# GNN with edge sorting on one core: indirect scatters in bunches, and gathers that wait for an earlier group

## The chip, the core and the metric

The kernel runs on one core of a Trainium2 chip. The metric is the device time of one execution in microseconds (us). The engines are TensorE (PE, with PEld for its weight loads), VectorE (DVE), ScalarE (ACT), GpSimd (POOL) and SyncE (SP), which here only starts DMAs and waits. Device times of this kernel are given as the median over runs; the profile comes from one execution.

## What is computed

The reference applies two layers to 6250 nodes of 256 features, with 200000 edges (`src`, `dst`, `edge_weight`; the edges come sorted by `dst`). Cut to what matters:

```
xn = layernorm(x)
x = x + gnn0(xn, src, dst) + mix0(xn)      # gnn0: softmax over a node's edges, then a weighted sum of rows
x = x + ffn0(layernorm(x))                 # the best-scored half of the nodes
xn = layernorm(x)
x = x + gnn1(xn, edge_weight, src, dst) + mix1(xn)
x = x + ffn1(x)                            # eight experts, two for each row

gnn0: w = sum(q[s] * k[d]) / 5;  alpha = softmax of w over the edges with the same d
      out = segment_sum(alpha * x[s], d)
gnn1: out = segment_sum((x @ W)[edge_col] * edge_val, edge_row) + b   # edge_row = src, edge_col = dst
```

`mix0` and `mix1` are linear attention with a small MLP. In both layers the GNN needs, for each edge, one row of a table, and adds the rows of a node.

## The kernel before, in words

`gps_kernel` walks through stages, each a block of programs for the five engines that ends when all of them have ended: a head that counts the edges and works out positions for a second order of the edges (`sort_edges`, from line 257), the dense part of the first layer (`first_layer`, 662), the walk over the edges for the first GNN (`edge_softmax`, 1837), routing and first FFN, the dense part of the second layer (`second_layer`, 1009), the walk for the second GNN (`edge_sums`, 2057), routing and second FFN.

**The scatters.** The second GNN runs over the edges in another order than the first. The records (three words: 12 bytes an edge) are copied into that order in DRAM by POOL's indirect DMAs: each takes 128 records from 128 partitions of an on-chip buffer and writes each to its own row of `records`. `SLOT` = 17 of them make a *half*: the buffers `slot_rec` and `slot_pos` have two halves, filled and emptied in turn. `class Turns` (523) is this work: a *turn* is both halves. One instance runs in the head (one turn), one in `first_layer` (`mv`, 18 turns), one in `second_layer` (27 turns): 46 turns, 92 halves, 1564 scatters. They run on POOL beside the dense stages' work on the other engines. SP's part (`sp`, 533 to 547) waits until the scatters of a half have landed (`sent[h]`, line 539; each scatter adds 16), then loads new records and positions into it (540, 541), which raises `filled[h]`. SP's loops in the two dense layers run some turns, then wait for positions that PE and DVE still compute, and go on; so the scatters come in several streams. POOL's part (550) waits for `filled[h]` (554), does a `settle` (555; lines 72 to 75), starts the 17 scatters (557), and at the end waits for all of them (561). A `settle` waits until the last settle has ended and then adds one cell to itself:

```python
def settle(pool, cell, settled, before):
    pool.wait_ge(settled, before)
    pool.tensor_tensor(cell, cell, cell, ALU.add).then_inc(settled, 1)
```

**The gathers.** `edge_walk` (1740) gives the two GNN stages their common part: the 200000 edges in 391 groups of 512 (`SUB` = 4 gathers of 128 rows), through a ring of 8 groups (`RING`). SP loads the records of group g (`load_records`, 1767) and then waits for the landing of the gathers of group g - 4 (`LAG`), which it reports in `arrived`. POOL, for each group, waits for the records (1787), reads from a table how far the use of the ring must have come and waits for that (1790, 1791), does a settle (1792), and starts the four gathers (1794), which raise `got[s]`, s being the place in the ring. The ACT, PE and DVE programs of the two stages (PE lines 1896 to 1923, and 2098) consume the rows and add them up. The two walks together have 782 groups and 3128 gathers. `near(t, s, n)` is the pair (round, place) of the group n steps away.

Nothing else sets the order on POOL: within a stage its program runs in the order written.

Of the kernel before, what the change touches and what calls it, by code (L numbers as in the profile page):

```python
# [28 lines left out]
SUB = 4  # L29
# [11 lines left out]
HH = P // HD  # L41
LN_EPS, ATT_EPS = 1e-5, 1e-6
TOPK = N // 2 - 1
SLOT = 17
BIG = 1e30
HEAD_COLS = 170
HEAD_TURNS = 1
# [24 lines left out]
# [4 lines that stand above are left out]
# [25 lines left out]
def gps_kernel(nc, A, out):  # L101
# [3 lines left out]
    def sem(name):  # L105

        held = nc.semaphore(name)
        phase_sems.append((held, held.__enter__()))
        return phase_sems[-1][1]

    def pool_dma_sem(name):

        return ctx.enter_context(nc.semaphore(name))
# [11 lines left out]
    def sb(c, name, shape, dt=F32):  # L125
        return c.enter_context(nc.sbuf_tensor(name, shape, dt))
# [16 lines left out]
    rec_d = [nc.dram_tensor(f"records{i}", [EP, RW], F32).ap() for i in range(2)]  # L143

    with ctx:
# [7 lines left out]
        cell = sb(ctx, "cell", [1, 1], I32)  # L153
        slot_pos = sb(ctx, "slot_pos", [P, 2, SLOT], I32)
        slot_rec = sb(ctx, "slot_rec", [P, 2, SLOT, RW])
        sent = [pool_dma_sem(f"sent{h}") for h in range(2)]
        sent_unsorted = [pool_dma_sem(f"sent_unsorted{h}") for h in range(2)]

        step_blk = [sb(ctx, f"step_blk{i}", [1, NS], I32) for i in range(2)]
# [97 lines left out]
        def sort_edges():  # L257

            names = ("dst", "src")
            with ExitStack() as c:  # L260
# [205 lines left out]

                turns = EC // (2 * SLOT)
                mv = Mover("unsorted", 0, 0, turns, sent_unsorted, 0)
# [15 lines left out]
        class Mover:  # L484
# [11 lines left out]
            def sp(self, sp):  # L496
                m = SLOT
                if self.turns:
                    with loop(sp, self.turns) as k:
                        for h in range(2):  # L500
                            cols = bass.ds(k * (2 * m) + (self.at + h * m), m)
                            sp.wait_ge(self.sent[h], k * (16 * m) + self.before)
                            sp.dma_start(slot_rec[:, h, 0:m, :], spill_rec[self.which][:, cols, :]).then_inc(self.filled[h], 16)
                            sp.dma_start(slot_pos[:, h, 0:m], spill_pos[self.which][:, cols]).then_inc(self.filled[h], 16)

            def pool(self, pool):
                m = SLOT
                if self.turns:
# [14 lines left out]
        class Turns:  # L523


            def __init__(self, name, turns):
                self.at, self.turns = moved[0], turns
                self.filled = [sem(f"{name}_filled{h}") for h in range(2)]
                self.settled = sem(name + "_settled")
                moved[0] += 2 * SLOT * turns  # L530

            def sp(self, sp, first, n):

                def turn(i):
                    for h in range(2):
                        at = self.at + first * 2 * SLOT + h * SLOT
                        cols = bass.ds(i * (2 * SLOT) + at, SLOT)
                        if not (isinstance(i, int) and self.at + first == 0):
                            sp.wait_ge(sent[h], i * (16 * SLOT) + 8 * (self.at + first * 2 * SLOT))
                        sp.dma_start(slot_rec[:, h, :, :], spill_rec[1][:, cols, :]).then_inc(self.filled[h], 16)  # L540
                        sp.dma_start(slot_pos[:, h, :], spill_pos[1][:, cols]).then_inc(self.filled[h], 16)

                if self.at + first == 0:
                    turn(0)
                    first, n = 1, n - 1
                if n:
                    with loop(sp, n) as i:
                        turn(i)

            def pool(self, pool):  # L550

                with loop(pool, self.turns) as i:
                    for h in range(2):
                        pool.wait_ge(self.filled[h], i * 32 + 32)
                        settle(pool, cell[0:1, 0:1], self.settled, i * 2 + h)
                        for j in range(SLOT):
                            pool.indirect_dma_start(  # L557
                                out=rec_d[1], out_offset=bass.IndirectOffsetOnAxis(ap=slot_pos[:, h, j:j + 1], axis=0),
                                in_=slot_rec[:, h, j, :], in_offset=None).then_inc(sent[h], 16)
                for h in range(2):  # L560
                    pool.wait_ge(sent[h], 8 * (self.at + 2 * SLOT * self.turns))

        class Rsqrt:

# [1175 lines left out]
        def edge_walk(name, which, table, width, rec_t, rec_free):  # L1740

            T = NG // RING
            rec_g = XN[:, :, :].rearrange("p b d -> p (b d)")[:, NB * D - RING * SUB * RW:NB * D].rearrange(
                "p (r s w) -> p r s w", r=RING, s=SUB)
            rows_t = XN[:, :, :].rearrange("p b d -> p (b d)")[:, 0:RING * SUB * width].rearrange(
                "p (r s w) -> p r s w", r=RING, s=SUB)
            rec_v = rec_d[which].rearrange("(g p s) w -> g p (s w)", p=P, s=SUB)  # L1750
            group_ready = [sem(f"{name}_group{s}") for s in range(RING)]
            rec_ready = [sem(f"{name}_rec{s}") for s in range(RING)]
            got = [pool_dma_sem(f"{name}_got{s}") for s in range(RING)]
            arrived, used, settled = (sem(f"{name}_{x}") for x in ("arrived", "used", "settled"))

            def each_group(eng, body):

                for s in range(RING):
                    body(0, s)
                with loop(eng, T - 1) as u:  # L1760
                    for s in range(RING):
                        body(u + 1, s)
                for s in range(NG - T * RING):
                    body(T, s)

            def load_records(eng, g, dst, ready):
                eng.dma_start(dst.rearrange("p s w -> p (s w)"),
                              rec_v[bass.ds(g, 1), :, :].rearrange("g p w -> (g p) w")).then_inc(ready, 16)

            def sp_part(sp):  # L1770

                def arrive(t, s):
                    sp.wait_ge(got[s], t * (16 * SUB) + 16 * SUB)
                    sp.sem_inc(arrived, 1)

                def body(t, s):
                    load_records(sp, t * RING + s, rec_g[:, s, :, :], group_ready[s])
                    if near(t, s, -LAG):
                        arrive(*near(t, s, -LAG))

                each_group(sp, body)
                for g in range(NG - LAG, NG):
                    arrive(g // RING, g % RING)

            def pool_part(pool):
                def body(t, s):
                    pool.wait_ge(group_ready[s], t * 16 + 16)
                    if not (isinstance(t, int) and t == 0):

                        n = pool.value_load(first_step[which][0:1, bass.ds((t - 1) * RING + s + 1, 1)], min_val=1, max_val=NS)  # L1790
                        pool.wait_ge(used, n)
                    settle(pool, cell[0:1, 0:1], settled, t * RING + s)
                    for j in range(SUB):
                        pool.indirect_dma_start(out=rows_t[:, s, j, :], out_offset=None, in_=table,  # L1794
                                                in_offset=bass.IndirectOffsetOnAxis(ap=rec_g[:, s, j, 1:2].bitcast(I32), axis=0)).then_inc(got[s], 16)

                each_group(pool, body)

            def group_of(eng, x):
                return eng.value_load(step_grp[which][0:1, bass.ds(x, 1)], min_val=0, max_val=NG - 1)  # L1800

            def step_records(act, t, s):

                g = group_of(act, step(t, s))
                act.wait_ge(rec_free[s], t)
                load_records(act, g, rec_t[:, s, :, :], rec_ready[s])

            def slot_of(g):
                return bass.ds(g % RING, 1)

            return rows_t, rec_ready, arrived, used, sp_part, pool_part, group_of, step_records, slot_of
# [12 lines left out]
        def step(t, s):  # L1824
            return t * RING + s

        def near(t, s, n):

            if isinstance(t, int) and not 0 <= t * RING + s + n < NS:
                return None  # L1830
            return t + (s + n) // RING, (s + n) % RING
# [540 lines left out]
```

## Time and profile before

| | us |
|---|---|
| median of three runs | 9424.36 |
| all three | 9391.0, 9424.36, 9424.58 |
| the profiled execution, its own time | 9412.99 |
| its span, first to last instruction | 9411.3 |
| mean granted TensorE clock | 0.771 |
| busy: PE, DVE, ACT, POOL | 5291.4, 3690.6, 1981.7, 4703.3 |

The time around the span is 1.7 us. Busy time counts the instructions of an engine, not its waits; the shares of an engine differ from stage to stage, so the page's 40 slices and tables over chosen windows say more than the totals. In a list of groups, "idle" is the time that the engine stood before these instructions, with what ended it; "issue" is time in which the profile shows nothing that the engine waited for. A granted clock of 1.0 is 2.4 GHz, 0.5 is 1.2 GHz. In windows, a stretch is given as start:end in us from the span's start.

### The profile page before, as it was taken

How to read it: one execution, taken by the hardware profiler on the slowest of the kernel's cores; microseconds unless marked ns; L12 is line 12 of the kernel's file. 1: busy time of each engine (PE TensorE's matmuls, PEld its weight loads, DVE VectorE, ACT ScalarE, POOL GpSimd, SP SyncE). 2: the span in 40 equal slices, each digit the busy share in tenths (PEclk: the TensorE clock that was granted, in tenths of full speed). 3: DMA queues.
4: the chain of work that ended last, by engine and by line, in shares of the span. 5: the costliest groups of instructions: out<-in, count | busy, mean ns of one | idle time of the engine just before them, and what ended most of it. 6: DMA issues, size and time to landing. Idle time of an engine off the chain costs nothing. (4 is left out here: it accounts for less than half of the span.)

```text
span 9411.3 us, 116831 instructions
## 1 busy us (share of the span) xinstructions
PE 5291.4 (56%) x22154; PEld 3879.4 (41%) x22155; DVE 3690.6 (39%) x14368; ACT 1981.7 (21%) x4706; POOL 4703.3 (50%) x5589
## 2 busy tenths in 40 slices
PE   0431176777777777876063461189454444444489
PEld 0320154555455555554052350078333333333367
DVE  6340154444444455556142240046333333333345
ACT  6110043333333333333021120023000000000034
POOL 3476501555555555554726327600566666666600
PEclk9765587888888888887576685599777777777789
DMA  2100000333333333332000000000233333333300
GB/s 77 30 4 3 5 1 23 89 87 84 82 85 81 76 82 83 80 77 78 3 1 3 2 19 5 5 7 1 70 91 90 92 91 91 90 90 91 91 27 18
DMA packets 505061, 495.27 MB, mean 53 GB/s; under 512 B 374732, under 2 KB 401877, under 8 KB 504149
## 3 DMA queue, kind: packets, MB, share of 16 engines
q0 software_dynamic: 200192, 432.72, 16.9%
q1 hardware_dynamic: 154712, 33.52, 2.0%
q10 hardware_dynamic: 150013, 27.32, 1.7%
q8 instruction: 65, 1.06, 0.0%
q14 instruction: 79, 0.65, 0.0%
HBM read 462.90 MB, written 30.23 MB: 52 GB/s over the span
## 5 line engine op out<-in xcount | busy, mean ns | idle before, releaser
L1794 POOL DMA_INDIRECT XN<-table,XN x3128 | 2988.5, 955 | 992.5 <-issue 939.5
L557 POOL DMA_INDIRECT records<-slot_rec,slot_pos x1564 | 1536.9, 983 | 594.1 <-issue 594.1
L2098 PE MATMUL gcn_psE<-XN,gcn_pE 128*125 x3520 | 1119.2, 483 | 1219.7 <-DVE gcn_pE L2114 968.1
L75 POOL TENSOR_TENSOR cell<-cell 1x1 int32<-1x1 int32 x874 | 163.6, 187 | 2660.4 <-DMA XN<-records 970.6
L2098 PEld LDWEIGHTS gcn_psE<-XN,gcn_pE 128*125 128x125 f32 x3520 | 826.1, 243 | 1512.8 <-issue 1351.9
L1923 PE MATMUL gat_psE<-XN,gat_pE 128*125 x3520 | 1047.8, 449 | 246.9 <-issue 166.5
L1923 PEld LDWEIGHTS gat_psE<-XN,gat_pE 128*125 128x125 f32 x3520 | 742.2, 222 | 391.5 <-issue 270.8
L2126 DVE TENSOR_TENSOR X<-X,gcn_psE 125x256 f32 x440 | 184.4, 419 | 1539.7 <-remote 1067.9
L1907 PE MATMUL gat_psS<-XN,gat_kTs 25*125 25x512 f32 x880 | 575.5, 737 | 208.7 <-ACT XN L1952 184.1
L2114 DVE TENSOR_SCALAR gcn_pE<-iota_n,gcn_lk,gcn_rec 128x125 f32<-128x125 f32 x1760 | 501.2, 362 | 16.0
L2180 ACT ACT_TABLE_LOAD x1 | 1.3, 1283 | 2345.4 <-PEq L117 2345.4
L2002 DVE TENSOR_SCALAR gat_pen<-gat_psB,iota_p 125x512 f32<-125x512 bf16 x440 | 328.7, 747 | 252.1 <-remote 216.3
L1976 ACT ACTIVATE gat_pE<-gat_psP 128x500 f32<-128x500 f32 x440 | 256.6, 583 | 671.5 <-PE gat_psP L1914 376.7
L1914 PE MATMUL gat_psP<-ident,XN 125*128 125x125 f32 x1760 | 295.0, 294 | 172.5 <-ACT gat_sc L1972 120.2
L1158 PE MATMUL b_bank<-room,b_wf 128*128 128x250 f32 x800 | 197.3, 401 | 277.2 <-issue 174.8
L1914 PEld LDWEIGHTS gat_psP<-ident,XN 125*128 125x128 f32 x1760 | 236.7, 155 | 258.6 <-ACT gat_sc L1972 137.5
L1896 PEld LDWEIGHTS gat_psA<-ident,XN 128*25 128x25 f32 x1760 | 160.7, 112 | 439.9 <-issue 392.6
L1896 PE MATMUL gat_psA<-ident,XN 128*25 128x128 f32 x1760 | 311.2, 306 | 29.2 <-ACT XN L1961 24.2
L1189 PE MATMUL b_bank<-b_wkv,room 128*125 128x256 f32 x400 | 111.3, 440 | 372.9 <-issue 369.6
L745 PE MATMUL a_bank<-room 128*125 128x256 f32 x200 | 74.2, 534 | 428.9 <-issue 367.8
L1971 ACT ACTIVATE XN<-XN,gat_nm 125x512 f32<-125x512 f32 x440 | 311.1, 707 | 14.1 <-issue 14.1
L2014 DVE CUSTOM_DVE_ANT_0 XN<-gat_psS,gat_pen 125x512 f32<-125x512 f32 x440 | 304.4, 692 | 0.0
(453 smaller groups left out, 8282.6 us busy)
## 6 DMA issues: line engine op xcount, KB each, us to landing
XN<-table,XN POOLq DMA_INDIRECT x3128
records<-slot_rec,slot_pos POOLq DMA_INDIRECT x1564
XN<-records SPq DMA_DIRECT2D x782, 6.0 KB
gat_rec<-records ACTq DMA_DIRECT2D x440, 6.0 KB
gcn_rec<-records ACTq DMA_DIRECT2D x440, 6.0 KB
table<-XN ACTq DMA_DIRECT2D x5, 1250.0 KB
table<-room ACTq DMA_DIRECT2D x25, 250.0 KB
out_x<-X SPq DMA_DIRECT2D x25, 250.0 KB
```

Of the source, the lines that this page charges most:

```text
L557: pool.indirect_dma_start(out=rec_d[1], out_offset=bass.IndirectOffsetOnAxis(ap=slot_pos[:, h, j:j + 1], axis=0), in_=slot_rec[:, h, j, :] ...
L1794: pool.indirect_dma_start(out=rows_t[:, s, j, :], out_offset=None, in_=table, in_offset=bass.IndirectOffsetOnAxis(ap=rec_g[:, s, j, 1:2].b ...
L1896: pe.transpose(psA[0:SMALL, j * P:(j + 1) * P], q_rows[:, s % 2, j * SMALL:(j + 1) * SMALL], ident[:, :])
L1907: pe.matmul(psS[d][0:B, :], kTs[:, d, :], qT[:, d, :], start=True, stop=True).then_inc(s_mm, 1)
L1914: last = pe.transpose(psP[:, j * B:(j + 1) * B], pT[:, d, j * P:(j + 1) * P], ident[0:B, 0:B])
L1923: last = pe.matmul(psE[d][0:B, 0:D], pE[:, d, j * B:(j + 1) * B], rows_t[:, slot_of(g), j, 0:D].rearrange("p a w -> p (a w)"), start=(j == ...
L1971: act.activation(pT[:, d, :], S[:, d, :], ACT.Exp, bias=nm[:, d:d + 1], scale=SC, accum_out=rs[:, d:d + 1])
L1976: act.activation(pE[:, d, :], psP[:, 0:SUB * B], ACT.Copy).then_inc(p_done, 1)
L2002: dve.tensor_scalar(pen[:, d, :], psB[0:B, :], iota_p[0:B, 0:1], -BIG, ALU.not_equal, ALU.mult).then_inc(pen_done, 1)
L2014: st(dve.tensor_tensor_reduce(out=S[:, d, :], in0=psS[d][0:B, :], in1=pen[:, d, :], scale=1.0, scalar=-BIG, op0=ALU.add, op1=ALU.max, accu ...
L2098: last = pe.matmul(psE[d][0:B, 0:D], pE[:, d, j, :], rows_t[:, slot_of(g), j, :].rearrange("p a w -> p (a w)"), start=(j == 0), stop=(j == ...
L2114: last = dve.tensor_scalar(pE[:, d, j, :], iota_n[:, :], lk[:, d, j:j + 1], rec_t[:, s, j, 2:3], ALU.is_equal, ALU.mult)
```

## The change

The 17 scatters of a half become bunches of 4, 4, 4 and 5. Each bunch has a semaphore of its own (per half), is preceded by a settle of its own, and waits until the bunch before last has landed (of the same half, or of the other one). SP waits for all four bunches before it reloads a half. In the gathers POOL also waits, before the settle of a group, for the landing of the group two before.

```diff
-SLOT = 17
+BUNCH = (4, 4, 4, 5)
+SLOT = sum(BUNCH)
...
-        sent = [pool_dma_sem(f"sent{h}") for h in range(2)]
+        sent = [[pool_dma_sem(f"sent{h}_{b}") for b in range(len(BUNCH))] for h in range(2)]
...
-                        if not (isinstance(i, int) and self.at + first == 0):
-                            sp.wait_ge(sent[h], i * (16 * SLOT) + 8 * (self.at + first * 2 * SLOT))
+                        before = self.at // (2 * SLOT) + first
+                        if before:
+                            for b, n in enumerate(BUNCH):
+                                sp.wait_ge(sent[h][b], i * (16 * n) + 16 * n * before)
...
+                before = self.at // (2 * SLOT)
+                assert before or self.turns == 1
+
+                def bunch(i, h, b):
+                    if b == 0:
+                        pool.wait_ge(self.filled[h], i * 32 + 32)
+                    if b >= 2:
+                        pool.wait_ge(sent[h][b - 2], i * (16 * BUNCH[b - 2]) + 16 * BUNCH[b - 2] * (before + 1))
+                    elif h:
+                        pool.wait_ge(sent[0][b + 2], i * (16 * BUNCH[b + 2]) + 16 * BUNCH[b + 2] * (before + 1))
+                    elif before:
+                        pool.wait_ge(sent[1][b + 2], i * (16 * BUNCH[b + 2]) + 16 * BUNCH[b + 2] * before)
+                    settle(pool, cell[0:1, 0:1], self.settled, i * 8 + h * 4 + b)
+                    first = sum(BUNCH[:b])
+                    for j in range(first, first + BUNCH[b]):
+                        pool.indirect_dma_start(
+                            out=rec_d[1], out_offset=bass.IndirectOffsetOnAxis(ap=slot_pos[:, h, j:j + 1], axis=0),
+                            in_=slot_rec[:, h, j, :], in_offset=None).then_inc(sent[h][b], 16)
+
                 with loop(pool, self.turns) as i:
                     for h in range(2):
-                        pool.wait_ge(self.filled[h], i * 32 + 32)
-                        settle(pool, cell[0:1, 0:1], self.settled, i * 2 + h)
-                        for j in range(SLOT):
-                            pool.indirect_dma_start(
-                                out=rec_d[1], out_offset=bass.IndirectOffsetOnAxis(ap=slot_pos[:, h, j:j + 1], axis=0),
-                                in_=slot_rec[:, h, j, :], in_offset=None).then_inc(sent[h], 16)
+                        for b in range(len(BUNCH)):
+                            bunch(i, h, b)
                 for h in range(2):
-                    pool.wait_ge(sent[h], 8 * (self.at + 2 * SLOT * self.turns))
+                    for b, n in enumerate(BUNCH):
+                        pool.wait_ge(sent[h][b], 16 * n * (before + self.turns))
...
                         pool.wait_ge(used, n)
+                    if near(t, s, -2):
+                        u, v = near(t, s, -2)
+                        pool.wait_ge(got[v], u * (16 * SUB) + 16 * SUB)
                     settle(pool, cell[0:1, 0:1], settled, t * RING + s)
```

## Rows read from the trace of the kernel before

**Rows 1.** The page's 40 slices: busy tenths of PE and POOL.

```profile
PE   0431176777777777876063461189454444444489
...
POOL 3476501555555555554726327600566666666600
```

**Rows 2.** Windows: us, busy (instructions) of PE, PEld, DVE, ACT, POOL, PEclk, DMA, GB/s.

```profile
459.00:566.00 107.00, 75.35 (x357) 58.16 (x358) 104.86 (x275) 22.40 (x56) 86.76 (x73) 0.88 0.04 5
566.00:739.00 173.00, 31.16 (x116) 21.75 (x114) 17.93 (x82) 5.66 (x14) 132.66 (x144) 0.56 0.04 3
739.00:1135.00 396.00, 50.99 (x145) 33.37 (x145) 20.76 (x93) 9.09 (x22) 265.77 (x288) 0.51 0.03 3
1140.00:1560.00 420.00, 311.32 (x1251) 234.58 (x1252) 232.89 (x874) 162.01 (x248) 0.00 (x0) 0.78 0.03 2
...
4650.00:4799.00 149.00, 14.35 (x42) 10.65 (x42) 12.98 (x82) 3.28 (x5) 99.62 (x107) 0.51 0.03 2
...
5163.00:5312.00 149.00, 25.12 (x60) 15.61 (x60) 0.00 (x0) 4.35 (x9) 99.41 (x109) 0.52 0.03 2
...
5735.00:6129.00 394.00, 45.89 (x143) 35.41 (x143) 2.77 (x4) 11.59 (x20) 263.85 (x287) 0.53 0.04 5
```

**Rows 3.** PE's timeline around the end of the first layer's last stream.

```profile
1119.72 0.37 PE L618 MATMUL a_bank<-room 125*128 125x129 f32 x1 [2.43 <-issue]
1122.52 0.37 PE L618 MATMUL a_bank<-room 125*128 125x129 f32 x1 [2.43 <-issue]
...
1140.01 3.74 PE L745 MATMUL a_bank<-room 128*125 128x256 f32 x8 [3.81 <-DVE room L944]
```

**Rows 4.** POOL's scatters in the groups by line, 566:739, then 739:1135.

```profile
L557 POOL DMA_INDIRECT records<-slot_rec,slot_pos x136 | 131.3, 966 | 40.2 <-issue 40.2
...
L557 POOL DMA_INDIRECT records<-slot_rec,slot_pos x272 | 262.9, 966 | 127.1 <-issue 127.1
```

**Rows 5.** The page's groups: scatters and settles of the whole span.

```profile
L557 POOL DMA_INDIRECT records<-slot_rec,slot_pos x1564 | 1536.9, 983 | 594.1 <-issue 594.1
...
L75 POOL TENSOR_TENSOR cell<-cell 1x1 int32<-1x1 int32 x874 | 163.6, 187 | 2660.4 <-DMA XN<-records 970.6
```

**Rows 6.** POOL's timeline late in a stream, across a boundary of halves.

```profile
784.62 0.96 POOL L557 DMA_INDIRECT records<-slot_rec,slot_pos  x1 [0.44 <-issue]
786.02 0.96 POOL L557 DMA_INDIRECT records<-slot_rec,slot_pos  x1 [0.44 <-issue]
788.12 0.96 POOL L557 DMA_INDIRECT records<-slot_rec,slot_pos  x1 [1.14 <-issue]
790.03 0.18 POOL L75 TENSOR_TENSOR cell<-cell 1x1 int32<-1x1 int32 x1 [0.95 <-issue]
790.92 1.08 POOL L557 DMA_INDIRECT records<-slot_rec,slot_pos  x1 [0.71 <-issue]
```

**Rows 7.** POOL's timeline: the last scatter of another half.

```profile
694.79 0.96 POOL L557 DMA_INDIRECT records<-slot_rec,slot_pos  x1 [0.30 <-issue]
```

**Rows 8.** SP's timeline just after it: the reload of that half.

```profile
697.07 0.33 SPq L540 DMA_DIRECT2D slot_rec<-spill_rec  x1
```

**Rows 9.** POOL's timeline early in the stream, across a boundary of halves.

```profile
629.80 0.96 POOL L557 DMA_INDIRECT records<-slot_rec,slot_pos  x1 [0.30 <-issue]
630.78 0.18 POOL L75 TENSOR_TENSOR cell<-cell 1x1 int32<-1x1 int32 x1
631.12 0.99 POOL L557 DMA_INDIRECT records<-slot_rec,slot_pos  x1 [0.16 <-issue]
```

**Rows 10.** POOL's timeline in the second walk: the last gather of a group.

```profile
7957.08 0.95 POOL L1794 DMA_INDIRECT XN<-table,XN  x1 [0.30 <-issue]
```

**Rows 11.** SP's timeline just after it: the next load of records.

```profile
7960.06 0.33 SPq L1767 DMA_DIRECT2D XN<-records  x1
```

**Rows 12.** POOL's settles in the walks, 1700:4300 and 6700:8900.

```profile
L75 POOL TENSOR_TENSOR cell<-cell 1x1 int32<-1x1 int32 x362 | 66.2, 183 | 657.2 <-PE gat_psE L1923 409.8 <-remote 245.6
...
L75 POOL TENSOR_TENSOR cell<-cell 1x1 int32<-1x1 int32 x371 | 69.8, 188 | 267.8 <-remote 224.6 <-PE gcn_psE L2098 27.5 <-issue 11.6
```

## The prediction

> **What bounds the kernel now.** I read the page's slices first. In the 4th and 5th slice, the 20th, and the 25th and 26th PE is at 0 or 1 tenth while POOL is at 5 to 7 [rows 1]: little but POOL works there. The windows by stretch come next [rows 2]. From 739 to 1135 us POOL runs 288 instructions while PE gets through 145 matmuls, 0.37 per us; from 1140, when POOL has nothing, PE runs 1251 in 420 us, 2.98 per us. PE's work is there all along and doesn't get on. The same pair of pictures stands before and after 4799, 5312 and 6129. So the scatter streams are on the path: in them the others make 0.37/2.98 = 12% of their free pace, and what POOL's stream lasts longer is lost to 88%.
>
> Why PE stands still shows in its timeline [rows 3]: independent small transposes start 2.80 us apart, each 0.37 busy after 2.43 of "issue", up to the end of the stream; then eight matmuls take 3.74 us together. Nothing that the profile names releases them: the instructions themselves come late. The clock is 0.51 in that stretch [rows 2], the lower level, after an almost idle PE; it doesn't explain gaps of 2.43 us. One exception counts: from 459 to 566 us DVE is busy throughout, the scatters are longer, and PE runs 357 matmuls in 107 us, 3.34 per us, beside 73 POOL instructions [rows 2].
>
> POOL suffers as well, later. From 566 to 739 a scatter costs 966 ns and 40.2/136 = 0.30 us of gap; from 739 on the gap is 127.1/272 = 0.47 [rows 4]. With 0.2 us for its settle [rows 6, 9] a half of 17 scatters takes (131.3 + 40.2)/8 + 0.2 = 21.6 us early in a stream and (262.9 + 127.1)/16 + 0.2 = 24.6 us late. In late stretches the steps are multiples of 0.70 us: 1.40, 2.10, 2.80 [rows 6]. I read this as one instruction of POOL per 0.70 us. The late windows hold 288 + 107 + 109 + 287 POOL instructions [rows 2], of which one in 18 is a settle: 747 scatters, 44 halves. Of 1564 scatters [rows 5] = 92 halves, 48 are early ones.
>
> **The change, part by part.**
>
> *What is limited.* At most nine scatters may be under way. How many are now? POOL issues the last scatter of a half at 694.79 [rows 7]; SP, which waits until all 17 have landed, reloads that half at 697.07 [rows 8]. So the last landed within 2.28 us of its start, in which POOL starts two. Nine is out of reach, and the wait for the bunch before last asks for scatters started at least four steps (5 us) earlier: it never waits for a transfer. Nothing is gained or lost by the limit itself unless late landings exist that these rows don't show (first rival).
>
> *Three settles more per half* (3 x 92 = 276). Early: last scatter of a half to first of the next is 631.12 - 629.80 = 1.32 us [rows 9] against a step of 1.27, so 0.05 us each. Late: 790.92 - 788.12 = 2.80 against 1.40 [rows 6], 1.40 us more. Over the whole late stretch it is less: 24.6 less 16 steps of 1.40 leaves 2.2 for the boundary, 0.8 more than a step. I take 1.0, with 0.8 and 1.4 as ends: 3.0 us per late half.
>
> *Four landing waits per half*, each on a count that depends on the turn, hence at least an instruction of its own. No row shows one alone. Below: nothing, if it rides on the settle. Above: two instructions, 1.40. I take one, 0.70 late (nearest to the step of rows 6), 0.05 early (the settle's price): 2.8 us per late half, from 0 to 5.6.
>
> *Late halves begin sooner.* In this stream eight halves run at the early step before the late one sets in (136 scatters [rows 4]). A half is now some 21 instructions of POOL (17 scatters, the settle, waits and the loop); with 28 the same number of instructions is through after six halves. In four streams that turns 8 early halves late, each by 24.6 - 21.6 = 3.0 plus 5.8. An estimate from these rows: 8 x 8.8 = 70 us, from 0.
>
> *Sum for the scatters.* 44 late halves x 5.8 = 255; 70; 40 early halves x 7 x 0.05 = 14. Together 339 us of longer streams. At 88% lost, 298 us. Low end: early prices everywhere, 92 x 0.35 = 32 us, or less than that. High end: 44 x (4.2 + 5.6) = 431, 8 x 12.8 = 102 and 14, all lost: 547 us.
>
> *SP.* Before each reload it waits for four semaphores for one. Behind them are queued only the two loads of that half. They begin at 697.07 [rows 8], at the start of the other half's 21 us. Three waits more, at two late steps each, are 4.2 us: the other half's scatters hide them. Without that cover each half would wait 4.2 us.
>
> *The gathers.* POOL also waits for the landing of group g-2 before it settles. Queued behind are the settle and four gathers; PE, which consumes them, would wait. In the rows POOL starts the last gather of a group at 7957.08 [rows 10], and SP, which waits for landings, goes on at 7960.06 [rows 11]: landed within 2.98 us. Group g-2 was issued a whole group, four gathers of 0.95 + 0.30 us, earlier: landed before the wait is reached. What is left is one instruction per group, 782 x 0.05 = 39 us at most; but POOL's settle stands 657.2 and 267.8 us in two windows, most of it for PE's use of the ring and what it cannot name [rows 12]. That idle hides it: 0. If the cover were gone, 39.
>
> *Total.* 9413 + 298 = 9711, say 9710 us; the profiled execution (9412.99) is 11 us under the median of the runs, less than the 0.5% (47 us) that a measurement of this kernel can tell from no change. The case's own range is 9480 to 9960.
>
> **A rule beside the rows.** Rows 7 and 8 show two scatters under way, so there is no long queue to cut. The Trainium skill, DMA: Bandwidth & Descriptors, section "Queues, rings and completion order", says that each DMA engine takes turns between queue rows packet by packet, so that many waiting scatters would not push back another row's packet; by it the limit alone brings nothing, as the rows have it too, and by it the sum would be the 298 us of instructions alone. In rows 3 PE's instructions come 2.80 us apart beside the stream. The Trainium skill, Runtime: NRT & Kernel Launch, section "Instruction fetch mechanics", says that a sequencer fetches its code on its own queue ahead of execution and mostly hides it; by that rule the late steps are no matter of code, and the time of the second rival would come out, 9445. The trace speaks against it.
>
> **Rivals.**
>
> *Faster: smaller bunches let the other engines' instructions through.* Place: the streams after 566 us. For it: the stretch 459 to 566, where slower scatters (about 1.5 us a step) left PE at 3.34 per us [rows 2]; the changed late step would average (24.6 + 5.8)/17 = 1.8 us, beyond that. Against it: from 739 on the step is slower already (1.45) and PE has not come back, and steps of 2.10 and 2.80 [rows 6] bring no relief. Price: the windows of scatters of rows 2 make 173 + 396 + 149 + 149 + 394 = 1261 us, and the early parts of three streams, 8 x 21.6 = 173 each, bring it to 1780. If PE went at 1.0 per us for 0.37, a third of the free pace for 12%, 0.22 x 1780 = 390 us of later work is done within: 9020. At the most all that follows is absorbed, 420 us after the first 569: by that share 1310 us in all, near 8100. It decides once PE in the streams passes about 0.9 per us, where the gain makes up for 339 us of longer streams. Chance 0.30, since the mechanism of the late instructions isn't known.
>
> *No change: waits and settles at their early price.* 9413 + 32 = 9445, within 0.5%. For it: a settle costs 0.05 us in rows 9. Against it: the 2.80 of rows 6. This is also what comes out if only the gathers' part counts. Chance 0.17.
>
> *Slower by a landing wait that binds.* If a scatter's landing took over 5 us in late stretches, each of 3 or 4 waits would cost the rest. Rows 7 and 8 are from the early part; 1 us per bunch, 44 x 4 x 1 = 176 us, would add to the forecast: 9870. Within its range; part of 0.53.
>
> **How the numbers follow.** Slower, the forecast with the last rival: 0.53. Same 0.17. Faster 0.30. The likeliest gives 9710. The high end is 9960. The low end has to take in half of the faster case (0.15) with the whole of "same" and nearly all of "slower" (0.48): 9000, just under the faster rival's price.
>
> **What would show it.** The changed trace should have 276 settles more (from the 874 of rows 5 to 1150), late halves of 30 us for 24.6, streams that end later (the first by some 90 us), PE at 0.4 per us within them, the late step reached after six halves for eight, and gather stages as long as before. No landing should be named as the releaser of a scatter. Wrong: late halves of 25 us (price of the waits), or a PE count in 739 to 1135 well above 145 (then the streams' grip on the instructions is broken, and the time falls).

## The result, and the profile after

The changed kernel takes 9398.18 us (median of 34 runs), the kernel before 9412.28 us (34 runs): a ratio of 0.9986, interval 0.998 to 0.9992. That is no change by the 0.5% of the prediction, which forecast 9710 us. The profiled execution took 9409.51 us, its span 9407.8.

The page's slices, PE and POOL, of the changed kernel:

```profile
PE   0431176777777778786055471189444444444579
...
POOL 3577601555555555554735527700566666666600
```

Nothing has moved but a tenth here and there [rows 1]. In the windows (columns as in [rows 2]) the picture of the streams is that of before:

```profile
566.00:739.00 173.00, 31.72 (x116) 21.56 (x116) 17.54 (x80) 5.65 (x14) 128.06 (x157) 0.57 0.04 3
739.00:1135.00 396.00, 57.47 (x175) 38.05 (x175) 27.72 (x124) 11.30 (x28) 283.97 (x348) 0.53 0.03 3
1140.00:1560.00 420.00, 311.03 (x1228) 234.17 (x1229) 232.22 (x864) 163.23 (x250) 0.00 (x0) 0.76 0.03 2
```

PE makes 175 matmuls in the late stretch for 145 [rows 2], 0.44 per us, and POOL 348 instructions for 288. POOL does more and isn't later. Where did the settles go? POOL's groups by line, for the whole first-layer stream, 566 to 1138 us, changed kernel first and the kernel before second:

```profile
L570 POOL DMA_INDIRECT records<-slot_rec,slot_pos x410 | 396.7, 968 | 116.5 <-issue 116.5
L76 POOL TENSOR_TENSOR cell<-cell 1x1 int32<-1x1 int32 x96 | 17.4, 182 | 41.0 <-remote 37.3 <-DMA records<-slot_rec,slot_pos 1.2 <-issue 1.0
```

```profile
L557 POOL DMA_INDIRECT records<-slot_rec,slot_pos x408 | 394.2, 966 | 167.3 <-issue 167.3
L75 POOL TENSOR_TENSOR cell<-cell 1x1 int32<-1x1 int32 x23 | 4.2, 185 | 2.1 <-issue 1.7
```

The 73 settles more add 13.2 us of work, and POOL's idle time is 11.9 us less (157.5 for 169.4). They fill idle time that was there. The wait for a landing ("DMA records") ended 1.2 us of it, and 4.8 us (four times) in the whole run. "Remote" is a release whose source the profile doesn't name; it isn't the landing waits, since `settles_only` below, which has none, stands 37.6 us at "remote" in this window. The timeline of POOL late in the stream shows where the idle now stands:

```profile
807.89 0.18 POOL L76 TENSOR_TENSOR cell<-cell 1x1 int32<-1x1 int32 x1 [0.58 <-remote]
808.23 0.98 POOL L570 DMA_INDIRECT records<-slot_rec,slot_pos  x1 [0.16 <-issue]
809.52 0.95 POOL L570 DMA_INDIRECT records<-slot_rec,slot_pos  x1 [0.30 <-issue]
810.78 0.96 POOL L570 DMA_INDIRECT records<-slot_rec,slot_pos  x1 [0.30 <-issue]
812.04 0.95 POOL L570 DMA_INDIRECT records<-slot_rec,slot_pos  x1 [0.30 <-issue]
814.20 0.18 POOL L76 TENSOR_TENSOR cell<-cell 1x1 int32<-1x1 int32 x1 [1.21 <-DMA records<-slot_rec,slot_pos]
...
818.36 0.96 POOL L570 DMA_INDIRECT records<-slot_rec,slot_pos  x1 [0.30 <-issue]
821.89 0.18 POOL L76 TENSOR_TENSOR cell<-cell 1x1 int32<-1x1 int32 x1 [2.58 <-remote]
```

Inside a bunch the step is the early one, 1.27, where the kernel before had 1.40 and 2.10 [rows 6]; what was spread over the scatters is gathered ahead of the settle. The sum is the same: the 19 halves after the onset of the late step take 21.8 to 27.9 us, 24.0 in the mean, where the prediction had 24.6 before and 30.4 after.

### The profile page after: what moved, and what is told of

Same layout as the page of the kernel before. It is cut to its first block and busy times, and to the rows that moved or that the text cites. A ratio compares the mean times of both kernels' runs of the same rounds, so it can differ in the third digit from the quotient of the medians.

```text
span 9407.8 us, 118548 instructions
## 1 busy us (share of the span) xinstructions
PE 5316.8 (57%) x22154; PEld 3896.6 (41%) x22155; DVE 3694.8 (39%) x14368; ACT 1980.0 (21%) x4706; POOL 4746.8 (50%) x5865
## 5 line engine op out<-in xcount | busy, mean ns | idle before, releaser
L76 POOL TENSOR_TENSOR cell<-cell 1x1 int32<-1x1 int32 x1150 | 218.2, 190 | 2768.1 <-DMA XN<-records 955.4
L2035 DVE COPY gat_mo<-edge_m 125x1 f32 x440 | 67.7, 154 | 606.6 <-PE gat_psS L1929 250.4
L1983 ACT ACTIVATE XN<-XN 128x100 f32 x440 | 126.8, 288 | 850.3 <-issue 832.1
```

## The experiments

Each ratio is to the kernel before in the same set of runs, since that kernel took from 9411 to 9510 us in the different sets. Two theories stood at first: **A**, the forecast's, that late in a stream POOL gets one instruction per 0.70 us and pays for each added one; **B**, that the late pace is per scatter and small instructions ride in it. A third, **C**, is that the landing waits free something that pays for the settles. The faster rival of the prediction comes in from `wide_each` on.

**The parts of the change.** `settles_only` is the changed kernel without any landing wait:

```diff
-                    if b >= 2:
-                        pool.wait_ge(sent[h][b - 2], ...)
...
-                        pool.wait_ge(got[v], u * (16 * SUB) + 16 * SUB)
```

> Keeps the bunches' settles, takes out their landing waits and the gathers' wait. Theory A (the forecast's step: late in a stream POOL gets one instruction per 0.70 us, each added one costs it): late halves of 27 us or more for the 24.6 of the kernel before, the time above 9500 us. Theory B (late in a stream the pace is set per scatter, about 1.4 us each, whatever small instructions stand between; the landing waits do nothing): late halves of 24 to 25 us as before and as after, the time within 0.5% of before, near the changed kernel's. Theory C (the landing waits free something, which pays for the settles): late halves of 27 us here though not in the changed kernel.

0.997 (0.9959 to 0.998), 9377 us: B. C falls as well: without the landing waits the settles still cost nothing. `gather_only` is the kernel before with the wait on `got[v]` alone.

> The kernel before with the gathers' wait alone. A and B both: the landing of group g-2 is long past, POOL's idle hides the instruction, the time within 0.3% of before. A rival: the small gain of the changed kernel (0.9986) comes from the walks, then this kernel has it too and settles_only doesn't.

1.0006 (0.9994 to 1.0019): the gathers' wait is free.

**More settles.** `settle_each` moves the settle into the loop over scatters:

```diff
-                        settle(pool, cell[0:1, 0:1], self.settled, i * 2 + h)
                         for j in range(SLOT):
+                            settle(pool, cell[0:1, 0:1], self.settled, i * (2 * SLOT) + (h * SLOT + j))
```

> The kernel before with a settle ahead of each of the 17 scatters of a half, 16 more per half, 1472 in all. Theory A: 16 x 0.8 us or more in each of 44 late halves, 560 us of longer streams, of which most is lost: 9900 us or more, late halves of 37 us. Theory B: the settle's 0.18 us goes into the idle of the late step, early halves grow by 16 x 0.05 = 0.8 us: 9400 to 9470 us, late halves of 24 to 26 us.

0.9561 (0.9524 to 0.9598), 9016 us. A is out, by sign; B was nearly right on the late halves (22.9 to 25.2 us for the 24 to 26 named) but didn't have the gain of 395 us. POOL's groups by line, 760 to 1150 us of this kernel:

```profile
L557 POOL DMA_INDIRECT records<-slot_rec,slot_pos x277 | 273.3, 987 | 44.9 <-issue 44.9
L75 POOL TENSOR_TENSOR cell<-cell 1x1 int32<-1x1 int32 x278 | 53.2, 191 | 18.8 <-remote 8.8 <-POOL cell L75 1.4
```

277 scatters in 390 us: a late step of 1.41, with 17 settles in a half, where the kernel before has 1.45 with one [rows 4, 6]. Adding instructions makes the late step no longer.

**A slower step.** `wide_each` replaces the cell in `settle_each` by a tile `pad` of 128 x 128 floats, `w64_each` and `w32_each` by 64 and 32 columns; `settle3_each` has three small settles ahead of each scatter.

```diff
+        pad = sb(ctx, "pad", [P, 128])
...
-                            settle(pool, cell[0:1, 0:1], self.settled, ...)
+                            settle(pool, pad[:, :], self.settled, ...)
```

> As settle_each, but the settle adds a 128 x 128 tile of floats (0.45 us in the one such addition of the profile before), so that no step can be under about 1.6 us. It computes the same records. Theory A: as settle_each or slower, 9900 us or more. Theory B without relief: streams of 92 x 17 x 1.6 = 2500 us for some 2110, 88% of it lost: about 9750. The faster rival (a slower step lets the other engines' instructions through, as in the stretch from 459 to 566 us of the kernel before, where the step was about 1.55): PE passes 1 matmul per us in the streams and the time falls under 9200.

0.8895 (0.888 to 0.891), 8379 us: the faster rival. Its streams are longer (27 us and more per half for 21.6 to 24.6), and PE isn't held back in them.

> wide_each with a 128 x 64 tile: the settle should take some 0.30 us, a step some 1.47 us. In wide_each POOL's streams outlast the others' work, so a shorter step pays 1564 x 0.12 = 190 us at most if PE still runs free: 8200 to 8380 us. If the point at which the others are held back lies above 1.47, PE falls to 1 to 2 per us and the time lies between wide_each and settle_each, 8500 to 8900 us.

0.8726 (0.8711 to 0.8742), 8223 us: as the first case had it. The timeline of POOL in `w64_each`:

```profile
999.80 0.30 POOL L75 TENSOR_TENSOR pad<-pad 128x64 f32<-128x64 f32 x1
1000.27 0.98 POOL L559 DMA_INDIRECT records<-slot_rec,slot_pos  x1 [0.17 <-issue]
1001.27 0.31 POOL L75 TENSOR_TENSOR pad<-pad 128x64 f32<-128x64 f32 x1
1001.75 0.98 POOL L559 DMA_INDIRECT records<-slot_rec,slot_pos  x1 [0.17 <-issue]
```

A step of 1.48. Its windows show what bounds the stage now: up to 960 us PE works at 3.2 matmuls per us beside the scatters, and then POOL is the last with its stream.

```profile
480.00:960.00 480.00, 366.40 (x1544) 276.99 (x1544) 294.29 (x1081) 180.83 (x294) 419.05 (x621) 0.80 0.05 4
960.00:1165.00 205.00, 0.00 (x0) 0.00 (x0) 7.46 (x14) 5.54 (x1) 178.28 (x273) 0.50 0.03 2
```

So each longer step costs from here on: from `w64_each` to `wide_each` 1564 x 0.11 = 172 us, and 156 were measured.

> w64_each with a 128 x 32 tile, a step of some 1.41 us between settle_each (1.35, 9016 us) and w64_each (1.48, 8222 us). If a step of 1.41 still leaves the other engines free, POOL's streams are 1564 x 0.07 = 110 us shorter and the time is 8100 to 8220 us. If the point from which they are held back lies between 1.41 and 1.48, PE falls behind in the streams and the time is 8400 to 8900 us.

0.889 (0.8874 to 0.8906), 8421 us: the point lies between 1.42 and 1.48.

> Three 1 x 1 settles ahead of each scatter for one: 51 settles per half, no tile. If what frees the others is the gap behind each scatter, whatever fills it, the step of some 1.8 us (1.27 and three times 0.18) or less gives the time of w64_each or wide_each, 8200 to 8600 us, PE at 3 per us. If it is the tile addition itself (its use of the memory, say), the time stays at 9000 us. Theory A (each added POOL instruction costs in late stretches): above 10000 us.

0.9726 (0.971 to 0.9742), 9214 us. The time is neither of those named: the step is 2.04, longer than expected, as three settles take 0.70 us together (3 x 0.18 = 0.54) and the next scatter starts 0.32 after them. PE is free all the same (801 matmuls in the table below), so a gap without a tile does it too. The streams are too long, 34 us and more per half: 1564 x (2.04 - 1.48) = 876 us more than in `w64_each`, and 991 were measured.

**Lumps, and limits that bind.** `pause_4` has the instructions of `wide_each` in another order, 4, 4, 4 and 5 additions ahead of as many scatters.

```diff
+                            if j in (0, 4, 8, 12):
+                                for k in range(j, 17 if j == 12 else j + 4):
+                                    settle(pool, pad[:, :], self.settled, ...)
```

> The instructions of wide_each in another order: the 17 additions of a 128 x 128 tile stand in lumps of 4, 4, 4 and 5 ahead of bunches of 4, 4, 4 and 5 scatters, without landing waits. POOL's work per half is the same (about 27 to 28 us), its scatters go 1.27 us apart within a bunch as in the changed kernel. Theory D1 (what holds the other engines back is the mean rate of the scatters): as wide_each, 8380 us within 1%. Theory D2 (what counts is the gap behind each scatter; bunches run at the full step inside, so a pause between them frees little): clearly slower than wide_each, between 8700 and 9700 us, PE in the streams well under the 3.2 matmuls per us of wide_each.

0.9087 (0.9071 to 0.9102), 8560 us. Neither number fits: 2% over `wide_each` where D1 allowed 1%, but PE is as free as there. The lumped half takes 28.95 us for 27.04, the pauses standing beside full steps of the scatters; 92 x 1.91 = 176 us of longer streams, against 181 measured. So it is the mean pace, as D1 has it, with the longer half as the price.

`landed_each` waits, ahead of each scatter, until the one before has landed:

```diff
+                            pool.wait_ge(sent[h], i * (16 * SLOT) + 16 * (SLOT * before + j))
+                            settle(pool, cell[0:1, 0:1], self.settled, ...)
```

> Settle and a wait ahead of each scatter until the one before has landed: one under way, the limit of the changed kernel (nine) made tight. A scatter lands some 1.75 us after its start, so a step is at least 2.1 us and a half 36 us or more. D1 and D2 both: PE runs free in the streams (3 per us), and POOL's streams, 36 halves of 36 us and more in the first layer and 54 in the second, set the end of the two dense stages: 8500 to 9100 us. If PE were held back by something other than the rate or the gap of scatters (their number of instructions, say), the time would rise to 10500 us.

1.123 (1.121 to 1.125), 10583 us. POOL's timeline in it:

```profile
799.84 0.98 POOL L565 DMA_INDIRECT records<-slot_rec,slot_pos  x1 [0.48 <-issue]
802.13 0.18 POOL L75 TENSOR_TENSOR cell<-cell 1x1 int32<-1x1 int32 x1 [1.31 <-DMA records<-slot_rec,slot_pos]
802.79 0.98 POOL L565 DMA_INDIRECT records<-slot_rec,slot_pos  x1 [0.48 <-issue]
```

The step is 2.95 us, not 2.1: a settle that waits for a landing starts 2.29 us after the scatter, and the next scatter 0.66 later. The time over 10500 would have spoken for the number of instructions, but PE's windows don't: 834 matmuls in 260 us. The streams are that long, 1564 x (2.95 - 1.48) = 2299 us more than in `w64_each`, and 2360 were measured.

`last_bunch` is the changed kernel with `b - 1` for `b - 2`: each bunch waits for the last one.

> The changed kernel with each bunch waiting for the landing of the last bunch for the last but one, so at most five scatters under way. By landed_each a scatter, the wait for its landing, the settle and the next scatter's start take 2.96 us, so each bunch gets one step of 2.96 for 1.27 to 1.32: a mean step of (3 x 1.27 + 2.96)/4 = 1.69 us, about that of pause_4 (1.70). If the pace of the scatters is what counts, the time is that of pause_4, 8560 us within 1%. If POOL's additions freed the others and waiting doesn't, it stays above 9000 us.

0.9037 (0.9019 to 0.9055), 8513 us, as forecast. POOL's timeline in it:

```profile
700.44 0.98 POOL L570 DMA_INDIRECT records<-slot_rec,slot_pos  x1 [0.51 <-issue]
...
704.25 0.95 POOL L570 DMA_INDIRECT records<-slot_rec,slot_pos  x1 [0.30 <-issue]
706.51 0.18 POOL L76 TENSOR_TENSOR cell<-cell 1x1 int32<-1x1 int32 x1 [1.31 <-DMA records<-slot_rec,slot_pos]
707.18 0.98 POOL L570 DMA_INDIRECT records<-slot_rec,slot_pos  x1 [0.49 <-issue]
```

Here the landing is named as the releaser, and four scatters take 6.74 us, 1.69 each (1.66 over a half, whose last bunch has five). `after_wide` is the changed kernel with its own waits and a `pad` of 448 columns in the bunches' settles; `wide_no_waits` is the same without any landing wait.

> The changed kernel with the same waits, its settles adding a 128 x 448 tile for one cell: about 0.18 + 447 x 0.0018 = 0.98 us (the slope from 1 x 1 to 128 x 128), 0.80 more per bunch, so a mean step of 1.28 + 4 x 0.80/17 = 1.47 us, that of w64_each. If the mean pace counts, 8222 us within 2%; if lumps free less than gaps behind each scatter, 8400 to 9000 us.

0.8667 (0.865 to 0.8684), 8163 us, the best measured here: four scatters in 5.91 us, 1.48 each, and 1.46 over a half. It beats `w64_each` by 0.6% because its streams are shorter: the one up to the end of the first layer ends at 1131.8 us for 1170.7, and that of the second layer lasts 1385.7 us for 1418.8. That is 72 us, and the two profiled executions are 73 apart (8152.79 and 8225.43).

> after_wide without any landing wait: four settles of a 128 x 448 tile per half between bunches, nothing limited, the gathers as before. If the pauses alone do it, the ratio of after_wide, 0.867 within 0.005, and PE at 800 in the window from 620 to 880 us. If the limit of nine helps once the pace is right, this kernel is slower than after_wide by over 1%.

0.8661 (0.8643 to 0.8678): the pauses do all of it, the limit of nine nothing.

**What of a scatter holds the others back.** `rows64` does each scatter as two of 64 rows, from tiles of 64 partitions that SP loads in four pieces.

```diff
-   out_offset=...(ap=slot_pos[:, h, j:j + 1], ...), in_=slot_rec[:, h, j, :]
+   out_offset=...(ap=half_pos[0][:, h, j:j + 1], ...), in_=half_rec[0][:, h, j, :]
+   out_offset=...(ap=half_pos[1][:, h, j:j + 1], ...), in_=half_rec[1][:, h, j, :]
```

> The kernel before with each scatter of 128 rows done as two of 64 rows, from tiles of 64 partitions (SP loads a half in four pieces): 34 indirect DMAs per half, the same records. R1 (what holds the others back is the number of indirect DMAs that POOL starts per us): if a scatter of 64 rows keeps most of its 0.96 us, DMAs go as fast as before or faster, so PE stays near the 93 matmuls of the kernel before in the window from 620 to 880 us, and the time rises above 10000 us with the longer streams. R2 (the number of rows written per us): the rate falls from 101 rows per us (128 in 1.27) toward 50 to 65, under the 86 of w64_each, so PE is near 800 in that window, and the time is set by POOL's streams of 34 steps of 1.0 to 1.27 us per half, 9000 to 10200 us.

1.2197 (1.2167 to 1.2227), 11593 us: R1. In the window that was named PE has 440 matmuls, against R1's 93, but 361 of them fall between 640 and 720 us, where DVE is busy for 75 of 80 us and POOL makes only 23 instructions. A later window shows the stream; here it is, with two rows of POOL's timeline from 702:

```profile
900.00:1200.00 300.00, 42.58 (x127) 28.00 (x127) 25.00 (x62) 6.77 (x18) 190.63 (x215) 0.53 0.02 1
```

```profile
702.04 0.90 POOL L560 DMA_INDIRECT records<-half_rec,half_pos  x1 [0.30 <-issue]
703.25 1.24 POOL L563 DMA_INDIRECT records<-half_rec,half_pos  x1 [0.30 <-issue]
```

A scatter of half the rows keeps 0.90 of 0.96 us. Unhindered that is 53 rows per us (64 in 1.20), far under the 86 of `w64_each`, and PE makes 0.42 matmuls per us. So it isn't the rows that hold the others back; the number of indirect DMAs started fits. So would the share of time that POOL spends in them, 0.90/1.20 = 75% here, 76% in the kernel before and 66% in `w64_each`. Against that share speaks the stretch from 459 to 566 us of the kernel before, where it is 85.1/107 = 80% and PE makes 3.34 matmuls per us:

```profile
L557 POOL DMA_INDIRECT records<-slot_rec,slot_pos x68 | 85.1, 1251 | 20.1 <-issue 20.1
```

No run varies the share by itself.

`walk_settles` puts a settle ahead of each gather of the walks.

> The kernel before with a settle ahead of each gather of the two walks for one per group; the scatters as before. If gathers hold the other engines' instructions back as scatters do, the walks' steps get shorter and the time falls by over 1% (under 9310). If they don't (a gather takes 0.96 us and lands after 2.45, and the other engines run 3 to 4 matmuls per us beside them), three settles more cost at most 0.15 us per group of 5 to 6.6 us: within 0.5% to 0.8% slower, 9400 to 9480.

1.0005 (0.999 to 1.002): there was no such loss in the walks to take away; in the first PE ran 8967 matmuls in 2600 us before. This doesn't show that gathers differ from scatters: in the kernel before they come in fours with pauses, 1450 in the 2600 us and 1484 in 2200 us of the second walk, 1.79 and 1.48 us each in the mean, a pace at which scatters free the others too.

**Together.** In the window from 620 to 880 us, PE's matmuls are the x of the first number:

```profile
620.00:880.00 260.00, 31.15 (x93) 20.46 (x94) 13.94 (x62) 5.66 (x14) 184.23 (x201) 0.52 0.03 3
```

```profile
620.00:880.00 260.00, 33.95 (x102) 21.84 (x102) 19.54 (x86) 7.36 (x17) 186.09 (x228) 0.53 0.03 3
```

```profile
620.00:880.00 260.00, 155.12 (x561) 115.00 (x560) 100.33 (x354) 74.00 (x112) 224.37 (x359) 0.71 0.03 3
```

```profile
620.00:880.00 260.00, 202.84 (x806) 152.34 (x805) 152.47 (x527) 106.26 (x160) 226.93 (x338) 0.78 0.03 3
```

These are the kernel before, the changed one, `w32_each` and `w64_each`. With the others, ordered by the step that POOL keeps where nothing hinders it (read from timelines; with bunches, the mean over a half):

| kernel | step, us | PE's matmuls, 620 to 880 | ratio |
|---|---|---|---|
| before | 1.27 | 93 | 1 |
| changed | 1.28 | 102 | 0.9986 |
| `settles_only` | 1.28 | 103 | 0.997 |
| `settle_each` | 1.35 | 183 | 0.956 |
| `w32_each` | 1.42 | 561 | 0.889 |
| `after_wide` | 1.46 | 799 | 0.867 |
| `wide_no_waits` | 1.47 | 819 | 0.866 |
| `w64_each` | 1.48 | 806 | 0.873 |
| `wide_each` | 1.59 | 792 | 0.890 |
| `last_bunch` | 1.66 | 804 | 0.904 |
| `pause_4` | 1.70 | 834 | 0.909 |
| `settle3_each` | 2.04 | 801 | 0.973 |
| `landed_each` | 2.95 | 834 | 1.123 |

Two things run against each other. Up to a step of some 1.46 to 1.48 us a slower pace frees the other engines; beyond it PE gets no more (some 800 in 260 us is 3.1 per us, about the 2.98 that it made without POOL [rows 2]), and each tenth of a us makes POOL's streams 1564 x 0.1 = 156 us longer. What counts is the step that POOL would keep by itself, not the one that comes about: late in a stream of the kernel before scatters also come 1.45 us apart, and PE is held all the same.

## Why the prediction was wrong

**What bounds the kernel** stood: the streams hold the other engines back; freeing them is worth 13%.

**The limit** stood: no landing wait costs anything to speak of (4.8 us in the run), and `wide_no_waits` and `after_wide` differ by 0.1%. A settle that waits for the last landing starts 2.29 us after the scatter (`landed_each`), less than two steps of 1.27, so nine stay out of reach. The Trainium skill, DMA: Bandwidth & Descriptors, "Queues, rings and completion order", says that each DMA engine takes turns between queue rows packet by packet. With two scatters under way no long queue arises, and no run here shows that rule at work.

**The step that failed** is the price of the settles and waits late in a stream: 3.0 and 2.8 us per half, 255 us in all. Late in the stream it measured nothing: 410 scatters with 96 settles took 571.6 us of POOL's time, 408 with 23 took 567.8; late halves take 24.0 us, not 30.4, and the first layer's last stream ends 3 us later (last scatter at 1136.06 us for 1132.84), not 90. The prediction had named late halves of 25 us as the sign that this price is wrong. Early in it the price is small as forecast (21.8 us for a half of 21.6; the prediction had 0.35 more). The reading under it, one instruction of POOL per 0.70 us, took the multiples of 0.70 in [rows 6] for the price of an instruction. The late step holds idle time that doesn't grow with POOL's instructions (17 settles in a half leave it at 1.41), and the settles went into it. Without that price nothing is left of the forecast slowdown.

**The sooner onset** came, even sooner than said (the fifth half is longer for the ninth), and cost nothing, for the same reason.

**The clear stretch from 459 to 566** was read rightly and weighed wrongly. The faster rival said that slower scatters let the others through, and that is so. I argued for it with a late step of 1.8 that the change would make, which it doesn't (1.28 unhindered), and against it with the late step of 1.45 that brought no relief. I read that step as a result of the hold-up, not a pace that POOL set, since a pace that it does set, 1.48, brings full relief.

**SP and the gathers** were costed at nothing, and `gather_only` bears that out. **No change** came out as the second rival's time, but not by its reason, early prices everywhere: the late ones are hidden in idle time.

**Fetching of code.** The Trainium skill, Runtime: NRT & Kernel Launch, "Instruction fetch mechanics", says that it is mostly hidden. If it is the code that comes late in [rows 3], which no run shows, it isn't hidden here: 93 matmuls in 260 us against 806 at a slower pace.

**Open** is by which path an indirect DMA started by POOL delays the instructions of other engines; that it goes by the number started, and not by the rows, rests on `rows64` alone.

## What to carry to other kernels

When several engines stand at "issue" beside a stream of indirect DMAs, vary the stream's pace before its depth: some 0.2 us of other work between scatters was worth 13% here, a limit of nine under way nothing. (The tighter limit of `last_bunch` helps as its pauses do.) A limit that the landing times show to be out of reach changes only what its waits cost, and an engine with idle time that is not its own takes small instructions for nothing. Choose the pace at which the others just come free; beyond it the stream is the bound.

## What the runs showed of the hardware

- Indirect scatters by POOL, 128 rows of 12 bytes, at 1.27 to 1.28 us each hold PE to 93 to 103 matmuls in 260 us; at 1.46 to 1.48 it makes 799 to 819. At 1.35 and 1.42 it is in between (183, 561).
- A scatter of 64 rows takes 0.90 us for 0.96, and holds the others back about as much (PE at 0.42 matmuls per us, for 0.37 late in the stream before).
- A settle that waits for a landing starts 2.29 us after the scatter and delays the next one by 0.66 more.
- An addition of two tiles on POOL takes 0.18 us for a cell, 0.30 for 128 x 64 and 0.95 for 128 x 448 floats.
